# Twelve linear-attention layers on one core: head values projected two groups at a time, in eight 32x32 tiles of the array instead of four

## The edit

The masked values of groups 1 and 3 (every second one) are stored one block of 32 rows further round (head block k in rows 32(k+1), modulo 128), so that their R products run on tiles (32(k+1), 32k), and those of groups 0 and 2 on the diagonal as before. R is done for two groups at once, the eight tiles taken in turn, into two banks. To have the values in their turned rows, M writes each group separately (eight products of 128 columns where there were four of 256), `key_value_means` projects the value means in eight tile products, `new_means` takes two products, output weights and value bias are loaded a second time in turned order (773 columns of `l_w` where there were 644), the means are spread by three DMAs instead of one, and the small GpSimd and VectorE operations on them are split by group. The order in a layer becomes R0+R1 M1 A0 A1 R2+R3 T0 A2 T1 A3 T2 T3.

```diff
@@ -118,7 +118,8 @@
     NL = 12
...
     B_Q, B_V, B_P, B_K = 640, 641, 642, 643
-    WCOLS = 644
+    W_P1, B_V1 = slice(644, 772), 772
+    WCOLS = 773
@@ -253,6 +254,9 @@
         own = ExitStack()
...
         G, NB, NQ = 4, B // 4, B // 2
+        HB = B // 2
+        by_turn = lambda v: v.rearrange("p (a g b) -> p a g b", a=2, g=2)
+        at = lambda k, g: slice(32 * ((k + g) % 4), 32 * ((k + g) % 4) + 32)
         NCH = 8
@@ -262,9 +266,8 @@
         hmask = sb(own, "l_hmask", [P, 4])
...
         z = sb(own, "l_z", [P, B])
-        kw, spread = sb(own, "l_kw", [P, 2 * B]), sb(own, "l_spread", [P, 8, 2 * B])
+        kw, spread = sb(own, "l_kw", [P, 2, 2, HB]), sb(own, "l_spread", [P, 2, 8, B])
         vb, ob = sb(own, "l_vb", [P, B]), sb(own, "l_ob", [P, B, 8])
-        HB = B // 2
         own_block = lambda t: t[:].rearrange("p b c -> p (b c)")[:, 0:B * 32].rearrange("p (b k) -> p b k", k=32)
@@ -287,7 +290,7 @@
         rest0, rest1 = (t[:].rearrange("p (k b) c -> p k (b c)", k=4) for t in (U, N))
...
         PARTS0, PARTS1 = parts[:, 0], parts[:, 1]
-        kw_rows = nc.dram_tensor("kw_rows", (P, 2 * B), FP32)
+        kw_rows = nc.dram_tensor("kw_rows", (2, P, B), FP32)
@@ -316,14 +319,14 @@
         d_wsc, g_wu, d_wr, g_wq, d_xsc, g_xu, d_xr, g_xq = (sem("q_" + n) for n in ("dwsc", "gwu", "dwr", "gwq", "dxsc", "gxu", "dxr", "gxq"))
...
-        middle_ = [("R", 0), ("M", 1), ("R", 1), ("A", 0), ("R", 2), ("A", 1), ("R", 3), ("A", 2), ("A", 3)]
         uses = [(0, "U", 0), (0, "U", 1), (0, "U", 2), (0, "M", 0), (0, "U", 3)]
         for l in range(NL):
-            uses += [(l,) + s for s in middle_]
+            last = "T" if l < NL - 1 else "F"
+            uses += [(l,) + s for s in (("R", 0), ("R", 1), ("M", 1), ("A", 0), ("A", 1), ("R", 2), ("R", 3),
+                                        (last, 0), ("A", 2), (last, 1), ("A", 3), (last, 2), (last, 3))]
             if l < NL - 1:
-                uses += [(l, "T", g) for g in range(NB)] + [(l, "S", q) for q in range(6)]
+                uses += [(l, "S", q) for q in range(6)]
                 uses += [(l + 1, "U", 0), (l, "S", 6), (l + 1, "U", 1), (l, "S", 7), (l + 1, "M", 0), (l + 1, "U", 2), (l + 1, "U", 3)]
-        uses += [(NL - 1, "F", g) for g in range(NB)]
         BANKS, SMALL = 7, 7
@@ -381,10 +384,12 @@
                         sp.wait_ge(s_m, ONE + l)
...
                     sp.wait_ge(s_kw, ONE + 2 * l + 2)
-                    sp.dma_start(kw_rows.ap(), kw[:]).then_inc(s_kwd, 16)
+                    sp.dma_start(kw_rows.ap().rearrange("g p c -> p g c"), kw[:].rearrange("p g k c -> p g (k c)")).then_inc(s_kwd, 16)
                     sp.wait_ge(s_kwd, ONE + 16 * l + 16)
-                    sp.dma_start(spread[:].rearrange("p j b -> p (j b)"),
-                                 kw_rows.ap().rearrange("(h j) b -> h (j b)", j=8)[:, None, :].broadcast_to([16, 8, 16 * B])).then_inc(s_spread, 16)
+                    heads = lambda g: kw_rows.ap()[g].rearrange("(h j) c -> h (j c)", j=8)
+                    for rows_to, g, h in ((slice(0, P), 0, slice(0, 16)), (slice(32, P), 1, slice(0, 12)), (slice(0, 32), 1, slice(12, 16))):
+                        sp.dma_start(spread[rows_to, g].rearrange("p j c -> p (j c)"),
+                                     heads(g)[h, None, :].broadcast_to([h.stop - h.start, 8, 8 * B])).then_inc(s_spread, 16)
@@ -430,8 +435,12 @@
                     pe.wait_ge(s_w[p], ONE + 16 * (l // 2) + 16)
...
                         pe.wait_ge(s_m, ONE + l)
-                    for k, W in enumerate((W_K, W_Q, W_V)):
-                        mm = nc.tensor.matmul(ps[:, SMALL, 16 + 16 * k:32 + 16 * k], w[:, p, W], means[:, l], start=True, stop=True)
+                    for k, W in enumerate((W_K, W_Q)):
+                        nc.tensor.matmul(ps[:, SMALL, 16 + 16 * k:32 + 16 * k], w[:, p, W], means[:, l], start=True, stop=True)
+                    for g in range(2):
+                        for k in range(4):
+                            mm = nc.tensor.matmul(by_turn(ps[at(k, g), SMALL, 48:64])[:, :, g], w[:, p, W_V][:, 32 * k:32 * k + 32],
+                                                  by_turn(means[:, l])[:, :, g], start=True, stop=True, tile_position=(0, at(k, g).start))
                     mm.then_inc(s_KW, 1)
@@ -439,6 +448,8 @@
                     if (l, kind, n) in before:
...
                     bs = range(G * n, G * n + G)
+                    if kind == "R" and n % 2 == 0:
+                        return
                     if kind == "U":
@@ -448,19 +459,22 @@
                         mm.then_inc(p_U, 1)
...
                         pe.wait_ge(e_U, ONE + NB * l + 2 * n + 2)
-                        for k in range(4):
-                            K = slice(32 * k, 32 * k + 32)
-                            mm = nc.tensor.matmul(o[K, 0:32 * HB], w[:, p, W_V][:, K], U[:, HB * n:HB * n + HB, K], start=True, stop=True,
-                                                  tile_position=(0, 32 * k))
+                        for g in range(2):
+                            for k in range(4):
+                                K = slice(32 * k, 32 * k + 32)
+                                mm = nc.tensor.matmul(o[at(k, g), P * g:P * g + P], w[:, p, W_V][:, K], U[:, rows(2 * n + g), K], start=True, stop=True,
+                                                      tile_position=(0, at(k, g).start))
                         mm.then_inc(p_M, 1)
...
                         pe.wait_ge(e_N, ONE + 2 * l + n // 2 + 1)
-                        for i, b in enumerate(bs):
+                        for i in range(G):
                             for k in range(4):
-                                K = slice(32 * k, 32 * k + 32)
-                                mm = nc.tensor.matmul(o[K, C * i:C * i + C], N32[K, b], w[K, p, W_P], start=True, stop=True,
-                                                      tile_position=(32 * k, 32 * k))
-                        mm.then_inc(p_R, 1)
+                                for g in range(2):
+                                    r = at(k, g)
+                                    mm = nc.tensor.matmul(bank(l, "R", n - 1 + g)[32 * k:32 * k + 32, C * i:C * i + C], N32[r, G * (n - 1 + g) + i],
+                                                          w[r, p, (W_P, W_P1)[g]], start=True, stop=True, tile_position=(r.start, 32 * k))
+                                    if i == G - 1 and k == 3:
+                                        mm.then_inc(p_R, 1)
                     elif kind == "A":
@@ -482,7 +496,9 @@
...
                     pe.wait_ge(s_z, ONE + l + 1)
-                    nc.tensor.matmul(ps[:, SMALL, 0:B], w[:, l % 2, W_P], z[:], start=True, stop=True).then_inc(s_Z, 1)
+                    for g in range(2):
+                        mm = nc.tensor.matmul(by_turn(ps[:, SMALL, 0:B])[:, :, g], w[:, l % 2, (W_P, W_P1)[g]], by_turn(z[:])[:, :, g], start=True, stop=True)
+                    mm.then_inc(s_Z, 1)
@@ -638,7 +654,7 @@
                                             ALU.add).then_inc(e_A, 1)
...
                 def query_sums(l):
-                    dve.wait_ge(s_zp, ONE + 2 * l + 2)
+                    dve.wait_ge(s_zp, ONE + 4 * l + 4)
                     nc.vector.tensor_reduce(z[:], prod32, AX.X, ALU.add).then_inc(s_z, 1)
@@ -649,9 +665,14 @@
                 def with_bias(l):
...
                     dve.wait_ge(s_KW, ONE + l + 1)
-                    nc.vector.tensor_scalar(kw[:, 0:B], ps[:, SMALL, 16:32], w[:, p, B_K:B_K + 1], None, ALU.add).then_inc(s_kw, 1)
-                    nc.vector.tensor_scalar(kw[:, B:2 * B], ps[:, SMALL, 32:48], w[:, p, B_Q:B_Q + 1], None, ALU.add).then_inc(s_kw, 1)
-                    nc.vector.tensor_scalar(vb[:], ps[:, SMALL, 48:64], w[:, p, B_V:B_V + 1], float(T), ALU.add, ALU.mult).then_inc(s_vb, 1)
+                    for k, bias in enumerate((B_K, B_Q)):
+                        nc.vector.tensor_scalar(kw[:, :, k].rearrange("p g (a b) -> p g a b", a=2),
+                                                ps[:, SMALL, 16 + 16 * k:32 + 16 * k].rearrange("p (a g b) -> p g a b", a=2, g=2),
+                                                w[:, p, bias:bias + 1], None, ALU.add).then_inc(s_kw, 1)
+                    for g, bias in enumerate((B_V, B_V1)):
+                        ins = nc.vector.tensor_scalar(by_turn(vb[:])[:, :, g], by_turn(ps[:, SMALL, 48:64])[:, :, g], w[:, p, bias:bias + 1], float(T),
+                                                      ALU.add, ALU.mult)
+                    ins.then_inc(s_vb, 1)
@@ -972,16 +993,20 @@
                 nc.gpsimd.tensor_copy(state[:, :, 2 * C:3 * C], eye[:, None, :].broadcast_to([P, B, C])).then_inc(s_acc, 1)
...
                 for l in range(NL):
-                    pool.wait_ge(s_spread, ONE + 16 * l + 16)
+                    pool.wait_ge(s_spread, ONE + 48 * l + 48)
                     pool.wait_ge(s_vb, ONE + l + 1)
```

(18 more changed lines are left out.)

## The program it belongs to

```python
for l in range(12):
    q, k, v = split(x @ Wqkv[l].T + bqkv[l])      # 16 heads of 8 channels
    s = k_heads.T @ v_heads / sqrt(8)             # 8x8 for each head, over all tokens
    x = x + merge(q_heads @ s) @ Wproj[l].T + bproj[l]
```

## The kernel as it stood

| what | value |
|---|---|
| median time, 3 runs | 2044.22 us (2042.11 to 2046.24) |
| the profiled execution: its time, its span | 2046.56 us, 2044.3 us |
| granted TensorE clock, mean | 0.967 |
| TensorE matmul busy | 1879.6 us (92%) |
| VectorE, ScalarE, GpSimd busy | 1398.7, 1217.8, 786.9 us |
| R products (L461), matmul instructions and busy time | 1536, 51.6 us |
| first and last start of an R product | 39.2 us, 313.3 us |

### Its profile

The page is one execution under the profiler, slowest core; times in us unless marked ns, Lnnn a source line. Parts: engine busy times, 40 slices in busy tenths (PEclk is TensorE's granted clock), DMA queues, the critical chain, the costliest instruction groups (busy, mean ns, idle before and its releaser), DMA issues. The chain is left out here.

```text
span 2044.3 us, 41690 instructions
## 1 busy us (share of the span) xinstructions
PE 1879.6 (92%) x17013; PEld 1339.1 (66%) x17013; DVE 1398.7 (68%) x2031; ACT 1217.8 (60%) x2386; POOL 786.9 (38%) x470
## 2 busy tenths in 40 slices
PE   7999999996998778799999999996799999969998
PEld 6777774453887557567676767674566666636665
DVE  4333336666998982577777777783799999954555
ACT  4333435765553675566666666664699999952222
POOL 2000014553000770024444444444788888830000
PEclk9999999997999997799999999998799999989999
DMA  2000000000000002000000000000000000015442
GB/s 81 26 23 21 20 14 1 1 1 1 1 1 10 1 1 65 14 2 1 2 2 2 2 2 2 2 1 1 1 2 2 2 2 2 2 44 123 95 95 58
DMA packets 31196, 37.04 MB, mean 18 GB/s; under 512 B 5952, under 2 KB 19424, under 8 KB 31008
## 3 DMA queue, kind: packets, MB, share of 16 engines
q1 hardware_dynamic: 31008, 34.38, 6.5%
HBM read 31.81 MB, written 2.56 MB: 17 GB/s over the span
## 5 line engine op out<-in xcount | busy, mean ns | idle before, releaser
L2240 POOL TENSOR_TENSOR b_lg<-b_lg,b_decay 128x2048 f32<-128x2048 f32 x64 | 291.0, 4546 | 49.5 <-DVE b_lg L2204 49.5
L1922 POOL TENSOR_TENSOR gl_AT<-gl_AT 128x768 f32<-128x768 f32 x64 | 130.2, 2035 | 298.5 <-DVE gl_AT L1867 298.5
L2167 ACT ACTIVATE b_lg<-b_lg,b_nm 128x256 f32<-128x256 f32 x512 | 217.5, 501 | 6.9 <-DVE b_nm L2209 6.9
L2204 DVE TENSOR_SCALAR b_lg<-ps 128x2048 f32<-128x2048 f32 x64 | 146.7, 2291 | 37.3 <-PE ps L2069 36.2
L2086 PE MATMUL ps<-eye,b_lg 128*128 128x128 f32 x1024 | 139.6, 280 | 14.4 <-ACT b_lg L2167 13.7
L2209 DVE TENSOR_REDUCE b_nm<-b_lg 128x8 f32<-128x2048 f32 x64 | 145.7, 2276 | 1.7 <-POOL b_lg L2240 1.5
L2086 PEld LDWEIGHTS ps<-eye,b_lg 128*128 128x128 f32 x1024 | 112.7, 142 | 47.0 <-ACT b_lg L2167 23.5
L231 DVE TENSOR_TENSOR_SCAN m_g<-m_du,m_a 128x1028 f32<-128x1028 f32 x64 | 140.9, 2275 | 1.7 <-ACT m_a L203 1.3
L170 PE MATMUL ps<-m_diag,m_g 128*128 128x128 f32 x1024 | 127.1, 282 | 14.9 <-DVE m_g L231 11.2
L170 PEld LDWEIGHTS ps<-m_diag,m_g 128*128 128x128 f32 x1024 | 120.5, 196 | 24.0 <-DVE m_g L231 22.5
L2405 ACT ACTIVATE x_a<-ps,x_b 128x512 f32<-128x512 f32 x72 | 49.5, 687 | 136.4 <-PE ps L2357 133.1
(11 more groups left out here) (386 smaller groups left out, 4633.4 us busy)
## 6 DMA issues: line engine op xcount, KB each, us to landing
x_gb<-gate_rows SPq DMA_DIRECT2D x14, 1024.0 KB, 9.7
l_w<-in_wl SPq DMA_DIRECT2D x12, 322.0 KB, 2.8
x_res<-in_x SPq DMA_DIRECT2D x8, 256.0 KB, 3.8
x_gb<-gate_rows SPq DMA_DIRECT2D x16, 128.0 KB, 3.0
out<-x_res SPq DMA_DIRECT2D x8, 256.0 KB, 2.3
x_w<-in_x_w SPq DMA_DIRECT2D x3, 576.0 KB, 5.5
l_spread<-kw_rows SPq DMA_DIRECT2D x12, 128.0 KB, 2.4
gl_bias<-in_g_bg SPq DMA_DIRECT2D x1, 512.0 KB, 5.3
```

The source lines that it names most:

```text
L1922: nc.gpsimd.tensor_tensor(A[:, 0], A[:, 0], A[:, 1], ALU.add).then_inc(s_sum, 1)
L2167: ins = nc.scalar.activation(lg[:, s % LG, k // 2, k % 2], lg[:, s % LG, k // 2, k % 2], ACT.Exp, bias=nm[:, s % LG, k:k + 1])
L2204: nc.vector.tensor_scalar(lg[:, s % LG].rearrange("p g t k -> p (g t k)"), ps[:, 0:4].rearrange("p g k -> p (g k)"), -CLAMP, CLAMP, ALU.ma ...
L2240: nc.gpsimd.tensor_tensor(lg[:, s % LG].rearrange("p g t k -> p g (t k)"), lg[:, s % LG].rearrange("p g t k -> p g (t k)"), decay[:].rearr ...
```

## Forecast, written ahead of the run

The prediction took TensorE to bound the first stage, busy for all of a 24.33 us layer. Gains of 1.9 less 1.05 us gave about 0.9 us a layer, 11 us in all: 2033 us, range 2022 to 2050.

## Measured

New time over old: 0.9954, so close to no change.

The changed kernel takes 2036.51 us (median of 14 runs) beside 2046.97 us for the kernel before in the same comparison: a ratio of 0.9954, 95% interval 0.9947 to 0.9961, which is about 9.4 us less (the two medians lie 10.5 us apart). The forecast was 2033 us, faster.

A forecast was written before the change was run, and what follows sets the result against it.

The forecast's parts named there:

- Streaming and not issue: R products: each tile's streaming bounds them, so eight tiles bring a pair from 2.0 us to 1.1 or 1.2.
- the way to a slower kernel: R's load and matmul pairs can't start closer than 26 to 31 ns: 2051 us; slower by over 0.2%, chance 0.16.
- Fewer changes of tile shape: Order of steps in a layer: fewer changes between tile shapes give perhaps 0.2 us more per layer.
- The wait for the copy of R: Ahead of A0: R0+R1 with M1 fill about 1.7 us, copy there at about 2.0; 0.3 to 0.4 us idle.
- The split products: Means: value means as sixteen small tile instructions add 0.4 us with the shape change; the new means' second product adds 0.25.
- M was to gain 0.05 us: M, column-tiled at 0.57 us and keeping its four tiles, may gain 0.05 us.
- "The spread has microseconds of slack": Spread of the means: with microseconds of slack, its three DMAs and the split small operations cost nothing.
- the sum: Per layer: 1.9 us gained less 1.05 added, about 0.9 us, 11 us in all over twelve layers.

## Review

### Why the prediction was right, and where its steps were not

**The main cause.** The kernel gains because the 32x32 products of R are bound by the streaming of each tile, and eight tiles stream side by side where four did. Two groups of them take 1.08 us from start to start. With the same order of steps and all products on the four diagonal tiles they took 1.88 us; that difference, 0.80 us a pair, is 1.60 us in a layer of 24, on an engine that had a product under way for the whole layer. In both kernels a round of instructions, one on each tile, starts every 0.11 us; a round has four of them there and eight here. In twelve layers that is 19.2 us, and the new order adds 2.9; what the change adds to the layers takes back 7.2, and in the profiled executions the first and the last layer another 5.9. The Trainium skill says of its 32x32 mode that tiles operate independently (TensorEngine Tiling (Array Packing), "Key Properties"); for tiles that share rows and columns, this run agrees, 1.08 against 1.88 us.

**Streaming and not issue.** The prediction put a pair at 1.1 or 1.2 us, and it was 1.08. The mechanism was right, but the rows that it was taken from didn't show it, so there was luck in it. They were 24 instructions on 64x64 tiles in another stage, which took 0.71 us: 30 ns apart, as R's own 32 in 1.00 us were 31 ns apart. They show that tiles which share rows and columns run together, and fit a bound by streaming and a bound by issue alike. What rules out the way to a slower kernel, that TensorE can't start these instructions closer than 26 to 31 ns apart, is the changed kernel itself: 64 in 1.08 us are 17 ns apart.

**Fewer changes of tile shape.** Forecast at 0.2 us a layer. The new order of steps alone, on the old tiles, took 0.24 us off the layer (24.33 to 24.09) and left the time at 2045.79 us against 2046.49. The two gains together were forecast at 1.9 us a layer and measured 1.84 (1.60 and 0.24). R's own 1.87 us in the timelines isn't to be set beside the 1.7 that the tiles were to bring, as it holds 0.27 us of the order: the pair on the old tiles took 1.88 us where two steps apart took 2.01.

**The wait for the copy of R.** Forecast at 0.3 to 0.4 us, measured 0.21: the copy was there 1.94 us after the pair's start and not 2.0, and the pair and M filled 1.73 of them. The mechanism was right, and the size a little too large.

**The split products.** The second product in the new means was put at 0.25 us and cost 0.22. The value means in eight tile products were put at 0.4 us and cost 0.10: sixteen such instructions take 0.31 us with their drain (0.24 from start to start). This is the term that was sized worst. The estimate counted a change of tile shape on top, and none is seen: these instructions begin 0.45 us behind the first of four full-width ones, at the 0.11 to 0.12 us apiece that those cost anyway. The Trainium skill says that a change of tiling mode drains TensorE (TensorEngine Tiling (Array Packing), "Key Properties"); the pause of 0.20 us in the weight loads between R and M fits that, and here no pause is seen. M was to gain 0.05 us and gained nothing: its row is 0.64 us long in both kernels, and 0.08 us of it, which the next step used to cover, now stand ahead of the wait.

**"The spread has microseconds of slack".** This step failed. It holds in the later layers, which took 23.10 us each with three DMAs and with one, and not in the first, where the chain from the means over memory to the masked values is all that TensorE waits for. There the first R came 1.65 us later. With one spreading DMA in place of the three, and the means written to memory in one row for each partition, it came 1.46 us sooner; 0.19 us remained with the operations split by group, which were to cost nothing either. In the profiled execution the granted clock was 0.50 behind the longer wait, and the first layer took 24.32 us; with one DMA it stayed at 1.00, and the layer took 23.10. The three DMAs alone don't decide that: in another run that kept them, and waited 3.09 us, the clock stayed up too.

**What the prediction didn't look at.** It reasoned on one middle layer and multiplied by twelve. At the end of the twelve, the new order puts the last A directly ahead of the last state products, and VectorE's parameter work between them now holds up its last copies: TensorE waits 2.17 us instead of 0.88. With that work moved behind the copies the wait was 0.88 us again. The wait comes from the order, as it is also there (2.16 us) with the order changed alone.

**Why the sum came out.** Two errors met, and that is luck. A layer gains more than forecast, 1.23 us and not 0.9, because the additions took 0.61 us of it (0.29 for M and the wait, 0.22, 0.10) and not the 1.05 of the sum; the value means are most of that. Twelve layers make 14.9 us and not 11. The two ends, which the sum didn't have, give back 2.9 us in waits, and in the profiled execution another 2.9 us by a lower clock behind them. The result is 9.0 us in this part and 9.4 us by the ratio of the whole, close to the 11 of the forecast, but not by the sum that the forecast made. The forecast of 2033 us also started from 2044.22, the median of three runs of the kernel before; its median of fourteen was 2046.97, which is most of the 3.5 us between 2033 and 2036.51.

### What to carry to other kernels

Where small products are bound by the time one tile needs for its columns, put neighbours on tiles that differ in row or column and let them alternate: 64 instructions went from 1.88 to 1.08 us. To place the operands, turn them by a block of rows where they are produced, and count what that splits: here 0.22 and 0.10 us a layer, and 0.21 of waiting, against 1.60 gained. A gain per iteration says nothing of the first and the last one: read those two on their own, as a chain that hides behind other work in the middle stands alone at the ends.

### What the runs showed of the hardware

- A tile takes a float32 instruction of 128 columns every 0.11 us, whether four tiles or eight are at work, and the instructions of a round on four tiles start 7 ns apart. Four tiles took 1.88 us for 64 instructions, eight took 1.08.
- TensorE seems to start a product on a free tile ahead of products that come before it in the program and wait for a busy tile. This is read from the rhythm of the starts, as the trace doesn't name the tile. With the two groups' products one behind the other, a second sequence of rounds began at 138.34 us, 0.03 us behind a round of the first, whose last starts came at 138.66; the pair took 1.49 us, between 1.88 with four tiles and 1.08 with the products alternating. The Trainium skill describes the like for weight loads, which are pulled ahead of products under way when their rows differ (TensorE: Matmul & The Clock Gate, Part 3, "The mechanism"). The Trainium skill says in the same section that matmuls themselves start in program order, which these starts contradict; here the measurement decides.
- Three spreading DMAs issued one behind the other took 2.29 us to issue, and one DMA of the same bytes 0.63 to 0.64; the first R, which waited for them, came 1.46 us later than with one DMA and a write to memory in one row.
- The granted clock fell to its lower level behind some waits of TensorE and not behind others of the same length: after 3.08 us and 3.06 us it did, after 3.09 us it didn't; after 2.17 us it did once and twice not, and after 2.16 us it did. What else decides it, these traces don't show.
